# Later row scaling, earlier gathers and an earlier expert choice at the borders of a mixture-of-experts kernel

### Which function is being tuned?

```python
def _L0_ffn_ref(x, gate_w, expert_bias, w1, w2, w3):
    ...
    scores = jax.nn.softmax((xf @ gate_w.T).astype(jnp.float32), axis=-1)
    _, sel = jax.lax.top_k(scores + expert_bias, TOP_K)          # 2 of 8 experts
    ...
    routed = xf[token_idx] * top_scores_sorted[:, None].astype(xf.dtype)
    routed_out = _grouped_ffn(routed, w1, w2, w3, counts)        # (silu(x w1) * (x w3)) w2, hidden 352
    out = jnp.zeros_like(xf).at[token_idx].add(routed_out)
    ...
x = x + _L0_attn_a_ref(_layernorm(x, axis=-1), L0_attn_a_W)
x = x + _L0_ffn_ref(_layernorm(x, axis=-1), ...)
x = x + _L0_attn_b_ref(_layernorm(x, axis=-1), ...)              # gated recurrence over time
x = x + _L0_ffn_ref(_layernorm(x, axis=-1), ...)
```

### Which lines change?

In halves two and three ScalarE scales the rows of the next half in four quarters of two tiles, not in two halves of four, and in later slots: the last two quarters stand behind (half two) or in (half three) the last slot, 22 or 23. The store of each half of the rows waits for two quarters. The row numbers, the ids and the experts of half four are computed one slot later. The root of the second norm's second batch stands one slot earlier on GpSimd. The first six gathers of half three are issued behind jobs 43, 44 and 45 in pairs, and those that follow in pairs behind later jobs, where all of the first nine stood behind job 45; those of half four are issued one job earlier. VectorE computes the softmax sum and the first choice of halves three and four ahead of that slot's product of silu and up product, not behind it.

```diff
--- before.py
+++ after.py
@@ -1013,21 +1013,21 @@
         FIRST_FETCH = 58
         ROOTS_IN_HEADS = {26: 0, 42: 1, 59: 2}
         IN_FIRST = {'stats': 4, 'apply': 5, 'turn': 6, 'logits': 7, 'softmax': 8, 'exp': 8, 'top': 9, 'first': 10, 'second': 11,
-                    'ranks': 12, 'weigh': 12, 'scale': (12, 13), 'slots': 13, 'spread': 14, 'lanes': (15, 16), 'number': 17,
+                    'ranks': 12, 'weigh': 12, 'scale': (12, 13, 13, 14), 'slots': 13, 'spread': 14, 'lanes': (15, 16), 'number': 17,
                     'ids': 17, 'experts': 18, 'taps': 19}
 
 
-        def later(first, scale):
+        def later(first, scale, number):
             at = {'add x': (0, 1), 'stats x': (1, 2), 'apply x': (2, 3), 'turn x': (3, 4), 'project': (4, 6), 'taps': (4, 6),
                   'conv f': (4, 7), 'tanh': (5, 8), 'conv i': (5, 8), 'gate': (5, 8), 'silu': (6, 9), 'recur': (6, 9),
                   'squares': (7, 10), 'finish': (8, 10), 'means': (8, 10), 'out': (10, 11),
                   'stats y': (10, 12), 'apply y': (11, 13), 'turn y': (12, 14),
                   'logits': 15, 'softmax': 15, 'exp': 15, 'top': 16, 'first': 16, 'second': 17, 'ranks': 18, 'weigh': 17,
-                  'scale': scale, 'slots': 18, 'spread': 19, 'lanes': (19, 20), 'number': 20, 'ids': 20, 'experts': 20,
-                  'root x': (-2, -1), 'rms': (6, 8), 'root y': (8, 10)}
+                  'scale': scale, 'slots': 18, 'spread': 19, 'lanes': (19, 20), 'number': number, 'ids': number, 'experts': number,
+                  'root x': (-2, -1), 'rms': (6, 8), 'root y': (8, 9)}
             return {k: tuple(n + first for n in slots) if type(slots) is tuple else slots + first for k, slots in at.items()}
 
-        IN_LATER = {1: later(3, (17, 18)), 2: later(1, (18, 19))}
+        IN_LATER = {1: later(3, (18, 19, 20, 20), 20), 2: later(1, (18, 19, 20, 20), 21)}
         LAST_SLOT = {0: JOBS, 1: 24, 2: JOBS, 3: JOBS}
         ADDS_IN_LAST = (4, 5)
 
@@ -1107,12 +1107,12 @@
                 a.wait_ge(s_eq, m + 1)
                 a.activation(injobid[:, :, 0, :], injob[:], ACT.Copy, scale=idhi[:, 0:1]).then_inc(s_in, 1)
 
-        def scale_scalar(m, part2):
+        def scale_scalar(m, quarter):
 
             a = nc.scalar
             hf = m % 2
             a.wait_ge(s_wts, m + 1)
-            for i in range(TB * part2, TB * part2 + TB):
+            for i in range(2 * quarter, 2 * quarter + 2):
                 for k in range(TOPK):
                     ins = a.activation(xs[:, i, k, :], xh[:, HT * hf + i, :], ACT.Copy, scale=wts[:, k, i:i + 1])
             ins.then_inc(s_scaled, 1)
@@ -1228,7 +1228,8 @@
                     norm_scalar(b, IN_HEADS[f"apply{b}"].index(U))
             for k in range(2):
                 if exp and U == IN_HEADS[f"scale{k}"]:
-                    scale_scalar(0, k)
+                    scale_scalar(0, 2 * k)
+                    scale_scalar(0, 2 * k + 1)
             for b in range(3):
                 if not exp and U + 1 == IN_HEADS[f"turn{b}"]:
                     turn_scalar(1, b, BK_X)
@@ -1255,7 +1256,7 @@
             sp = nc.sync
             flat = xs_d[m].rearrange("(p i k) c -> p i k c", p=P, i=HT)
             for k in range(2):
-                sp.wait_ge(s_scaled, 2 * m + k + 1)
+                sp.wait_ge(s_scaled, 4 * m + 2 * k + 2)
                 sp.dma_start(flat[:, TB * k:TB * k + TB], xs[:, TB * k:TB * k + TB]).then_inc(s_xs, 16)
 
         def gather_pool(J):
@@ -1487,7 +1488,7 @@
                 prepare_scalar(m + 1, "exp")
             if s == at["spread"]:
                 prepare_scalar(m + 1, "high")
-            for k in range(2):
+            for k in range(4):
                 if s == at["scale"][k]:
                     scale_scalar(m + 1, k)
 
@@ -1506,6 +1507,9 @@
             if J == 0:
                 v.wait_ge(s_D, GROUPS * GH)
                 link(v.memset(hid[:, :, HID:HP], 0.0))
+            if m in (1, 2) and s == IN_LATER[m]["top"]:
+                prepare_vector(m + 1, "top")
+                prepare_vector(m + 1, "first")
             mix_vector(J)
             between_vector(m, s)
             if s == JOBS - 1:
@@ -1558,7 +1562,7 @@
                 return
             for stage in VECTOR_STAGES:
                 place = at["spread"] if stage == "spread2" else at["lanes"][int(stage[-1])] if stage[:-1] == "lanes" else at[stage]
-                if s == place:
+                if s == place and not (m and stage in ("top", "first")):
                     prepare_vector(m + 1, stage)
 
 
@@ -1716,7 +1720,7 @@
 
 
             m, s = divmod(J, JOBS)
-            return (J - ROWS, max(17 + s // 2, J - 9), max(2 * JOBS - 1, J - 9), max(3 * JOBS - 3 + s // 2, J - 9))[m]
+            return (J - ROWS, max(17 + s // 2, J - 9), max(2 * JOBS - 3 + s // 2, J - 9), max(3 * JOBS - 4 + s // 2, J - 9))[m]
 
         def jobs_pool():
 
```

### Where does the old version spend its time?

How to read it: one execution, slowest core, us unless ns; L and a number is a source line. 1 busy time by engine, 2 the same in 40 slices (tenths; PEclk the granted TensorE clock), 3 DMA queues, 4 the chain that set the end, 5 groups by cost and what they waited for, 6 DMA issues and landing times.

```text
span 600.3 us, 11571 instructions
## 1 busy us (share of the span) xinstructions
PE 465.3 (77%) x3860; PEld 332.1 (55%) x3889; DVE 327.0 (54%) x746; ACT 335.0 (56%) x656; POOL 304.2 (51%) x324
## 2 busy tenths in 40 slices
PE   2644899979889688688795989875888986768791
PEld 1433466656556455467574657664657764546570
DVE  4756767886985897053350466735567544122121
ACT  1552878887886868346652456463455464324350
POOL 3102465564564238646456475725565733566641
PEclk9985799998999679799897998997989987799996
DMA  5055055164156810201401311204111212321213
GB/s 144 7 140 102 2 135 104 27 140 83 33 129 211 164 72 24 49 22 45 103 30 48 99 40 34 35 26 168 34 40 36 37 26 84 105 85 40 45 31 118
DMA packets 36563, 43.52 MB, mean 72 GB/s; under 512 B 5996, under 2 KB 31492, under 8 KB 36484
## 3 DMA queue, kind: packets, MB, share of 16 engines
q1 hardware_dynamic: 30620, 30.72, 20.0%
q0 software_dynamic: 5888, 12.07, 8.2%
HBM read 25.91 MB, written 15.86 MB: 70 GB/s over the span
## 4 chain that ended last, share of the span: by engine, by line
PE 47%; ACT 17%; DVE 12%; issue 10%; another core or an unknown queue 5%; POOL 4%; DMA 3%; DVEq 1%; SPq 0%; ACTq 0%; POOLq 0%
PE ps L1376 8%; PE ps L1363 8%; PE ps L1360 7%; ACT PP L876 5%; PE ps L1326 4%; PE ps L773 3%; ACT E L885 3%; ACT xT L1117 2%; DVE A L829 2%; PE ps L1330 2%; PE ps L518 2%; PE ps L757 2%; PE ps L1593 2%; PE ps L759 1%
## 5 line engine op out<-in xcount | busy, mean ns | idle before, releaser
L1282 POOL DMA_INDIRECT token_out<-ysb,id_out x92 | 93.4, 1015 | 117.7 <-ACT ysb L1441 91.6
L1501 DVE TENSOR_TENSOR hid<-silu,ps 128x352 f32<-128x352 f32 x92 | 47.8, 520 | 159.7 <-PE ps L1363 69.3
L925 POOL TENSOR_TENSOR PP<-PP,E 128x512 f32<-128x512 f32 x64 | 82.1, 1283 | 89.3 <-ACT PP L876 89.2
L829 DVE TENSOR_SCALAR A<-ps 128x1024 int32<-128x1024 int32 x80 | 97.2, 1221 | 23.8 <-PE ps L735 22.7
L1272 POOL DMA_INDIRECT tiled<-scaled_rows,id_in x92 | 90.1, 979 | 26.2 <-issue 24.4
L876 ACT ACTIVATE PP<-A,feps 128x1024 f32<-128x1024 f32 x80 | 92.2, 1152 | 11.0 <-DVE A L829 10.9
L1342 ACT ACTIVATE turned<-ps 128x512 f32<-128x512 f32 (+2 forms) x104 | 56.9, 547 | 74.0 <-PE ps L1330 40.5
L1376 PE MATMUL ps<-room,turned 128*128 x552 | 82.7, 288 | 16.2 <-ACT ysb L1441 12.0
L1360 PE MATMUL ps<-room,turned 128*128 x184 | 78.8, 512 | 17.0 <-ACT silu L1434 13.4
L1376 PEld LDWEIGHTS ps<-room,turned 128*128 128x128 f32 x552 | 73.1, 201 | 19.9 <-issue 19.8
L1363 PE MATMUL ps<-room,turned 128*128 x184 | 75.9, 496 | 0.0
(11 more groups left out here) (204 smaller groups left out, 656.9 us busy)
## 6 DMA issues: line engine op xcount, KB each, us to landing
QS<-parts SPq DMA_DIRECT2D x24, 192.0 KB
KS<-parts SPq DMA_DIRECT2D x24, 192.0 KB
parts<-room SPq DMA_DIRECT2D x32, 128.0 KB, 2.4
scaled_rows<-xT SPq DMA_DIRECT2D x8, 512.0 KB
yb<-token_out SPq DMA_DIRECT2D x8, 512.0 KB
room<-in_L_ffn_w_dram SPq DMA_DIRECT2D x2, 1408.0 KB, 8.0
tiled<-scaled_rows,id_in POOLq DMA_INDIRECT x92
token_out<-ysb,id_out POOLq DMA_INDIRECT x92
```

Of the source, the lines that this page charges most:

```text
L829: v.tensor_scalar(A[:, U % 3, :].bitcast(I32), ps[:, bank:bank + 2, :].rearrange("p k t -> p (k t)").bitcast(I32), 0x7fffffff, None, ALU.b ...
L925: g.tensor_tensor(w, w, E[:, hh % 4, :], MUL).then_inc(s_PD, 1)
L1282: g.indirect_dma_start(yr_d[m], bass.IndirectOffsetOnAxis(ap=id_out[:, m % 2, s:s + 1], axis=0), ysb[:, J % OUTS, :], None).then_inc(s_ret ...
```

### How fast was the old version?

| what | value |
|---|---|
| median of 3 runs | 607.51 us (601.88 to 608.83) |
| the profiled execution's own time | 603.28 us |
| its span | 600.3 us |
| PE busy | 465.3 us, 77% |
| ACT, DVE, POOL busy | 335.0, 327.0, 304.2 us |
| ScalarE's eight scalings at 402.14 us | 2.44 us, after 2.28 us of idling for the weights |
| readback of the residual (SyncE), end of half two | issued at 416.09 us |
| VectorE adds it | at 424.28 us |

### What did the forecast say?

At the borders, what counts is when the next half's first row lands, then whether GpSimd, in program order, has gathered each row asked for. 8 us lost, 4.5 gained: 3.5 us slower, 611 us, range 602 to 619.

### Faster or slower?

The edit cost 1.4% of the run time.

The changed kernel takes 612.88 us (median of 20 runs, 607.83 to 620.3) against 604.49 us before (median of 20, 598.11 to 614.18; the 607.51 us above are the median of three of them). The ratio is 1.0145, with a 95% interval of 1.0112 to 1.0178: about 8.8 us slower. All ratios here compare the fast runs of both kernels alone, so they can differ from the quotient of the medians.

A forecast was written before the change was run, and what follows sets the result against it.

The forecast's parts named there:

- the row that comes too late: Into half three: row seven, gathered behind GpSimd's second root, reaches TensorE near 441, 9 us late, one absorbed by existing waits.
- the late return: Into half three: half two's last return moves from 413.24 to near 421.8, so VectorE waits for the residual, 2.5 us later.
- the first gather of half three: Border into half three: last scaling near 412.3, some 3 us of store, gather near 415.4 against 414.58; nothing gained.
- the give-back of 4.5 us: Both borders: relief of ScalarE, earlier gathers of half four and the earlier second-normalization root, about 4.5 us back in all.
- the earlier gathers of half four: Into half four: about 1.5 us gained, and rows issued one job earlier end the 1.91 us wait before 528.44.
- the earlier root of the second normalization: Root of the second norm's second batch, earlier on GpSimd: counted within the 4.5 us back, no size of its own.
- the alternative: Last jobs of both halves end earlier, stores and gathers land 5 us sooner: 600 us; faster by over 1% given 0.13.

The follow-up runs named there:

- the late return alone: Kernel before, with four gathers of half three ahead of and between the returns of jobs 44 and 45, the next five behind job 45: 605.16 us, ratio 1.0061.

### Why the direction was right and the size too small

The main cause of the 8.8 us is the order in which GpSimd issues the gathers of half three, and in it above all that the seventh of them stands behind a norm root. With that order alone put back, the changed kernel takes 604.8 us, 0.3% (-0.1 to 0.8%) over the kernel before; that order alone, put into the kernel before, makes it 1.3% (0.2 to 2.5%) slower.

The prediction was 611 us, 3.5 us slower, with a range of 602 to 619; measured were 612.88 us and 8.8 us slower. That the two times lie so close is in part luck: the 3.5 us were added to 607.51 us, the median of three runs of the kernel before, where twenty give 604.49. As a difference, less than half of the loss was forecast, and slower by over 1%, which came, had been given 0.36 against 0.51 for within 1%.

In what follows, "less 4.4" means a time of the changed kernel's trace less the 4.4 us by which it is behind at the end of half one, and the border stretch is the time from ScalarE's copy of half two's last output to that of job 9 of half three: 49.19 us before, 59.02 in the changed kernel, each from one trace.

- **Right: the row that comes too late.** The prediction said that row seven of half three would be gathered only behind the second norm root that GpSimd computes there, and would reach TensorE near 441, which is 9 us late. In the changed trace the root starts at 442.38, the gather at 443.60, and TensorE turns the row at 446.25 after 5.72 us of idling; less 4.4, 446.25 is 441.9. This part alone (both returns first, but six gathers instead of nine ahead of the roots) made the kernel 5.0 us slower, and lengthened the border stretch by 5.3 us. It is the largest single term. That 441.9 is so near 441 is luck in part, as the steps to it missed in both directions. The late return was to push the root back by 2.5 us, but with the late return alone the root started 21.98 us behind the last output, against 21.28 before, so 0.7 us. From gather to TensorE it was 2.65 us, not 3.3. The first gather, put 0.8 us later, came 2.9 us later, and with it the root: in the changed kernel it started 26.46 us behind the last output.
- **Right in its mechanism, mis-sized: the late return.** The last return of half two was to move from 413.24 to near 421.8 and hold VectorE's add until 428.5. It came at 428.31 and the add at 434.86, after 3.57 us of waiting; less 4.4 they are 423.9 and 430.5, each 2 us later than predicted. The output of the last job had been in its buffer since 415.92 + 0.28 = 416.20, so it stood finished for 12.1 us: 5.7 us until the first gather could start, and 6.4 us behind that gather, three more and another return. All of them went out in GpSimd's program order. The Trainium skill, page "PSUM — Partial Sum Buffer", section "Engine vs sequencer instructions", has the queues of ScalarE, VectorE and GpSimd as strict FIFO, and the trace agrees with those 12.1 us. From the issue of the readback to the add it was 434.86 - 431.55 = 3.3 us, where I took 4.1 from the end of the kernel. The Trainium skill, page "DMA: Bandwidth & Descriptors", section "Anatomy of one DMA — SWDGE (gpsimd) path", fits a DMA as about 2.0 us and its bytes at 436 GB/s; for 512 KB an estimate by it is 3.2 us. This readback is issued by SyncE, not by GpSimd, so the agreement is of the size only. The late return alone measured 0.6% (0.2 to 1.0%) slower, though its trace has lost nothing any more by job 9. With the late row in place it adds nothing to the border stretch (54.50 against 54.54 us): the second root, behind which the row stands, starts 21.92 us behind the last output with both and 21.95 with the late row alone.
- **Mis-sized: the first gather of half three.** The step read "last scaling near 412.3, some 3 us of store, first gather near 415.4", 0.8 us later than before. Measured, less 4.4 us, the last scaling ended at 414.1 and the first gather began at 417.5, so 2.9 us later than the 414.58 before. The store took 3.4 us from the end of the scaling to the gather; the scaling was late because the copies of the last two outputs, which stand ahead of it on ScalarE, were themselves delayed by the copy of the row numbers and the second quarter of scaling between the last jobs (412.40 to 414.08). This is what separates the changed kernel (border stretch 59.02 us) from the kernel before with the new gathers alone (54.50): with the scaling back in its old slots the changed kernel has 54.32.
- **Wrong: the give-back of 4.5 us.** The step was that ScalarE, free of eight scalings between two jobs, the earlier gathers of half four and an earlier norm root would give back about 4.5 us.
  - Of the scaling: from the output of job 16 of half two to its last output the changed kernel is 1.6 us quicker (18.03 against 19.64 us; with the new slots the traces give 16.4 to 18.3, with the old ones 19.6 to 20.3), but the first gather then starts 6.0 us behind the last output instead of 1.9 us: 4.1 us lost for 1.6 gained. With the scaling put back into its old slots the trace is 2.5 us shorter from job 16 of half two to job 9 of half three (74.57 against 77.05 us). The kernel was still 1.3% (0.2 to 2.4%) over the one before, so in the time no worth of the move, either way, could be measured.
  - Of half four: from the last output of half three to the end of the kernel, the lag against before went from 12.55 to 12.40 us. The earlier gathers of half four, which I put at 1.5 plus 1.91 us, gave 0.15, less than traces differ there (the last outputs of halves three and four are 74.9 to 77.8 us apart over all eight). The first of them could not use its earlier place, as it waited 3.91 us with no releaser in the profile; its row numbers had been ready for 2.3 us, and the last scaling had ended 3.6 us before. The wait of 1.91 us at 528.44 is gone, but 2.68 us are waited before the first row, against 1.63 before, and ScalarE has a stop of 4.50 us that the profile puts to no engine of the kernel.
  - Of the earlier root of the second normalization: it did shorten VectorE's wait from 1.20 to 0.27 us, and the lag fell from 4.36 to 2.27 us at the output of job 14 of half two; two outputs later it was 4.85.
- **Right: the alternative did not come.** By the strongest other way the stores would have landed 5 us sooner. They landed later, since the last eight scalings stand behind the last output.
- **What was left out.** TensorE runs slow after the long wait, and the prediction had no term for it: 1.8 us behind row seven, which is told below.

In sum: the loss was put at 8 us, and the border stretch lost 9.8; the gain was put at 4.5, and outside the border stretch the changed trace gained 1.8 (1.1 in half two, 0.7 behind job 9 of half three). That leaves 8.0 us from the end of half one to the last output in the two traces, near the 8.8 of the times. No run took the late row alone out of the changed kernel, so how its loss divides between the row, the return and the late first gather is known only from these stretches.

### What carries over to other kernels?

Where one engine issues both the loads of the next stage and the stores of this one, and runs in program order, count for each load what stands ahead of it: issuing a load sooner can hold finished stores behind a wait, and spreading loads out to the pace of the jobs can put one of them behind work that waits for another engine (here a root behind VectorE's statistics). Before work is moved out of the last jobs of a stage to behind them, compare what the jobs gain (1.6 us here) with the delay of whatever the next stage needs first (4.1 us). A bundle of small moves is measured part by part: here one line, put back, brought the time to within 0.8% of the kernel before.

### What did the runs show of the hardware?

TensorE pays again after a wait. Late in the 5.72 us stop before row seven and just behind it the granted clock fell; the windows show it (stretch, busy us of PE, PEld, DVE, ACT and POOL with their instructions, granted clock, DMA share, GB/s), first of the changed kernel:

```profile
444.00:446.00 2.00, 0.00 (x0) 0.00 (x0) 0.65 (x3) 0.00 (x0) 1.58 (x2) 0.50 0.10 33
446.00:450.00 4.00, 3.75 (x14) 3.24 (x15) 0.00 (x0) 1.47 (x3) 2.92 (x3) 0.51 0.22 47
450.00:458.00 8.00, 7.34 (x37) 4.64 (x35) 2.77 (x4) 3.69 (x7) 4.85 (x5) 1.00 0.19 52
```

and of the kernel before at the same jobs:

```profile
434.00:442.00 8.00, 7.40 (x37) 4.79 (x36) 5.10 (x11) 4.92 (x9) 6.28 (x7) 1.00 0.12 35
```

A granted clock of 0.50 or 0.51 is the lower of the two levels, 1.2 instead of 2.4 GHz. The six matmuls of the product took 1.57 us at it and 0.83 us at full clock, the four turns of the normed rows behind them 1.06 against 0.60, and the two matmuls by w1 of the next job 1.34 against 0.76: together 1.8 us that come on top of the wait itself.

Waits on a store that another queue made can appear under "issue": the 9.57 us at the first gather have no releaser in the profile, while the row numbers had been ready for 5 us (written from 416.76) and the last scaling ended 3.4 us before. With the scaling in its old slots the same gather waits 4.76 us and is released by the row numbers; as only the scaling, and with it the store, was moved, the store is what is left to have held it.
